# Pair products of 24 fields: another order of pairs and loads, and larger chunks of W

## The edit

The order of the pairs is new. Fields 0 to 4 are loaded twice, with fields 5 to 16 in between: first the pairs among fields 17 to 23, then those of fields 0 to 4 among themselves and with 17 to 23, then those of 5 to 16 with 17 to 23 and among themselves, and at last those of the reloaded fields 0 to 4 with 5 to 16. By this plan 224 pairs leave in coupled stores; the last six always go alone. A page that came free less than six pairs ago is not taken for a field while another is free. Fields are asked for ten pairs ahead instead of eight. W comes in 46 chunks of six pairs with two slots instead of 69 chunks of four with three, and on ScalarE's queue a chunk is issued ahead of the fields of the same pair, at the third pair of a chunk. There are 29 field loads instead of 28.

```diff
@@ -8,18 +8,23 @@
 BLOCK = 512
 HALF = 1024
 PAGES = 24
-STREAMED = 5
+
+TWICE = 5
+EARLY = 7
 X_SLOTS = 5
-W_CHUNK = 4
-W_SLOTS = 3
+W_CHUNK = 6
+W_SLOTS = 2
 SPLIT_SLOTS = 5
 
 POOL_BLOCKS = (0, 1, 3)
 DVE_BLOCK = 2
-X_AHEAD = 8
+X_AHEAD = 10
 
 ENOUGH_FREE = 8
 
+RESTED = 6
+SINGLE_AT_END = 6
+
 
 class Plan:
 
@@ -27,32 +32,36 @@
 
 
 
+
+
     def __init__(self, fields):
-        s = STREAMED
-        rows = [(i, list(range(i + 1, s))) for i in range(s - 1)]
-        rows += [(i, list(range(max(i + 1, s), fields))) for i in range(fields - 2, -1, -1)]
+        twice, early, between = range(TWICE), range(fields - EARLY, fields), range(TWICE, fields - EARLY)
+        rows = [(i, list(early)[i - fields + EARLY + 1:], 1) for i in reversed(early[:-1])]
+        rows += [(i, list(twice)[i + 1:] + list(early), 1) for i in reversed(twice)]
+        rows += [(i, list(early) + list(range(i + 1, fields - EARLY)), 1) for i in reversed(between)]
+        rows += [(i, list(between), 2) for i in reversed(twice)]
         self.rows = rows
-        self.pairs = [(i, j) for i, js in rows for j in js]
+        self.pairs = [(i, j) for i, js, _ in rows for j in js]
         assert sorted(self.pairs) == [(i, j) for i in range(fields) for j in range(i + 1, fields)]
         self.row_of, self.first, self.last = [], [], []
-        for r, (_, js) in enumerate(rows):
+        for r, (_, js, _) in enumerate(rows):
             self.first.append(len(self.row_of))
             self.row_of += [r] * len(js)
             self.last.append(len(self.row_of) - 1)
 
         n = len(self.pairs)
+
         end_of_use = {}
         for q, (i, j) in enumerate(self.pairs):
-            end_of_use[j] = q
-
+            end_of_use[j, 1] = q
+        for r, (i, _, nth) in enumerate(rows):
+            end_of_use[i, nth] = max(self.first[r], end_of_use.get((i, nth), 0))
 
 
         loads = [[] for _ in range(n + 1)]
-        loads[0] += [(f, 1) for f in range(s)] + [(fields - 1, 1), (fields - 2, 1)]
-        for r in range(s, len(rows)):
-            i = rows[r][0]
-            if i != s - 1:
-                loads[self.first[r] - X_AHEAD].append((i, 2 if i < s else 1))
+        loads[0] += [(fields - 2, 1), (fields - 1, 1)]
+        for r, (i, _, nth) in enumerate(rows[1:], 1):
+            loads[max(0, self.first[r] - X_AHEAD)].append((i, nth))
         self.loads = loads
 
 
@@ -62,45 +71,45 @@
         self.page_stores = []
 
         stores, last_store = [0] * PAGES, [None] * PAGES
-        gone, freed = {}, {}
+        gone, freed, free_since = {}, {}, [-RESTED] * PAGES
         self.load_after, self.load_freed, self.piece_after = {}, {}, []
 
         def take(k):
             free.remove(k)
             return k
 
-        def for_field():
-            alone = [k for k in free if k ^ 1 not in free]
-            return take((alone or free)[0])
+        def for_field(q):
+            rested = [k for k in free if q - free_since[k] >= RESTED]
+            alone = [k for k in rested if k ^ 1 not in free]
+            return take((alone or rested or free)[0])
+
+        def put_back(k, q):
+            free.append(k)
+            free_since[k] = q
 
         for q in range(n):
             if q:
                 for page in gone.pop(q - 1, ()):
-                    free.append(page)
+                    put_back(page, q)
                     freed[page] = q
                 if not self.joined[q - 1]:
-                    free.append(self.piece_page[q - 1])
+                    put_back(self.piece_page[q - 1], q)
                 elif q % 2 == 0:
-                    free += self.piece_page[q - 2:q]
+                    for page in self.piece_page[q - 2:q]:
+                        put_back(page, q)
             for f, nth in loads[q]:
-                page = for_field()
+                page = for_field(q)
                 self.field_page[f, nth] = page
                 self.load_after[f, nth] = last_store[page]
                 self.load_freed[f, nth] = freed.pop(page, 0)
-                if f >= s:
-                    at = end_of_use[f]
-                else:
-
-                    splits = [self.first[r] for r, (i, _) in enumerate(rows) if i == f]
-                    at = splits[-1] if nth == 2 or f == s - 1 else max(splits[0], end_of_use.get(f, 0))
-                gone.setdefault(at, []).append(page)
+                gone.setdefault(end_of_use[f, nth], []).append(page)
             if q % 2 and self.joined[q - 1]:
                 page = self.piece_page[q - 1] + 1
                 self.joined.append(True)
             else:
                 low = [k for k in free if k % 2 == 0 and k + 1 in free]
                 enough = len(free) >= ENOUGH_FREE and low != []
-                self.joined.append(enough and q % 2 == 0 and q + 1 < self.first[-1])
+                self.joined.append(enough and q % 2 == 0 and q + 1 < n - SINGLE_AT_END)
                 page = take(low[0]) if self.joined[q] else take(free[0])
                 if self.joined[q]:
                     take(page + 1)
@@ -116,8 +125,7 @@
 
     def row_load(self, r):
 
-        i = self.rows[r][0]
-        return (i, 2 if r > STREAMED - 1 and i < STREAMED - 1 else 1)
+        return (self.rows[r][0], self.rows[r][2])
 
     def loaded(self, f, nth):
 
@@ -313,12 +321,12 @@
             for q in range(PAIRS):
                 if q + SPLIT_SLOTS - 1 < PAIRS:
                     round_w(q + SPLIT_SLOTS - 1)
+                c = q // W_CHUNK + W_SLOTS
+                if q % W_CHUNK == 2 and c < CHUNKS:
+                    load_w(c)
                 if q:
                     for f, nth in plan.loads[q]:
                         load_x(f, nth)
-                c = q // W_CHUNK + W_SLOTS
-                if q % W_CHUNK == 1 and c < CHUNKS:
-                    load_w(c)
                 r = plan.row_of[q]
                 if r + 1 < ROWS:
                     early = max(plan.first[r], plan.last[r] - 1)
@@ -338,7 +346,8 @@
                                         x_hi[g % X_SLOTS][:].bitcast(f32), ALU.subtract).then_inc(x_split_dve, 1)
 
             split_x(0, DVE_BLOCK)
-            landed = set()
+
+            landed = {plan.rows[0][0]}
             for q in range(PAIRS):
                 r = plan.row_of[q]
                 if r + 1 < ROWS and q == plan.last[r]:
```

## What the kernel has to compute

```python
# x: (2048, 24, 128), W: (276, 128, 128)
pairs = np.array(list(itertools.combinations(range(F), 2)), dtype=np.int32)
pi, pj = (pairs[:, 0], pairs[:, 1])
xi = x[:, pi, :]
xj = x[:, pj, :]
p = jnp.einsum('bpe,pef->bpf', xi, W) * xj
```

## Where the time went without the edit

| what | before |
| --- | --- |
| time, median of three runs (lowest, highest) | 818.65 us (818.63, 819.86) |
| the profiled execution's own time | 818.45 us |
| its span | 816.5 us |
| busy: TensorE matmul / VectorE | 770.3 us (94%) / 678.4 us (83%) |
| busy: GpSimd / ScalarE | 240.7 us (29%) / 147.5 us (18%) |
| moved by DMA | 337.47 MB, mean 413 GB/s |
| chain of work that ended last | PE 50%, DMA 35%, DVE 10% |
| stores: single / coupled | 167 of 1024 KB / 54 of 2048 KB |
| loads: fields of 1024 KB / W of 256 KB | 27, and one in four parts / 69 |

### One profiled run, no edit

One profiled execution on the slowest core, in us unless ns is written; L12 is line 12 of the kernel. 1 busy time (PEld: TensorE's weight loads), 2 busy tenths in 40 slices (PEclk: granted clock), 3 DMA queues, 4 the chain that ended last, 5 costly groups with the idle time before them and its releaser, 6 DMA issues.

```text
span 816.5 us, 9245 instructions
## 1 busy us (share of the span) xinstructions
PE 770.3 (94%) x3312; PEld 621.6 (76%) x3312; DVE 678.4 (83%) x581; ACT 147.5 (18%) x385; POOL 240.7 (29%) x361
## 2 busy tenths in 40 slices
PE   6999999999998999899989999999999999999995
PEld 4778788887776777677767877888778788787884
DVE  3999789988786979696969869899799798896995
ACT  3542221122110121111102111121110210212110
POOL 4884343333131322231313122131221411312210
PEclk9999999999999999999999999999999999999998
DMA  8999999999999999999999999999999999999997
GB/s 348 431 428 426 431 426 425 430 427 427 427 432 428 427 428 426 420 425 417 404 416 379 411 405 385 424 408 417 394 409 425 414 411 411 419 419 392 409 425 324
DMA packets 46845, 337.47 MB, mean 413 GB/s; under 512 B 5200, under 2 KB 5200, under 8 KB 15056
## 3 DMA queue, kind: packets, MB, share of 16 engines
q1 hardware_dynamic: 34272, 297.55, 87.1%
q10 hardware_dynamic: 12528, 39.33, 12.5%
HBM read 47.45 MB, written 289.41 MB: 413 GB/s over the span
## 4 chain that ended last, share of the span: by engine, by line
PE 50%; DMA 35%; DVE 10%; issue 2%; POOL 2%; ACT 0%; DVEq 0%; POOLq 0%
DMA out_dram<-pages 35%; PE prod_ps L265 17%; PE prod_ps L267 17%; PE prod_ps L266 17%; DVE pages L361 9%; POOL x_lo L229 1%; DVE x_lo L337 1%; DMA pages<-x_dram 0%; POOL w_lo L221 0%; DVE pages L366 0%; ACT x_hi L306 0%; DVEq L139 0%; POOLq L220 0%
## 5 line engine op out<-in xcount | busy, mean ns | idle before, releaser
L361 DVE TENSOR_TENSOR pages<-prod_ps,pages 128x1024 f32<-128x1024 f32 x550 | 646.6, 1218 | 113.7 <-DMA out_dram<-pages 90.0
L265 PE MATMUL prod_ps<-x_hi,w_hi 128*128 128x512 f32 x1104 | 437.3, 396 | 37.4 <-DVE pages L361 15.9
L267 PE MATMUL prod_ps<-x_hi,w_lo 128*128 128x512 f32 x1104 | 432.6, 392 | 0.0
L266 PE MATMUL prod_ps<-x_lo,w_hi 128*128 128x512 f32 x1104 | 432.4, 392 | 0.0
L221 POOL TENSOR_TENSOR w_lo<-w_sb,w_hi 128x128 fp32r<-128x128 f32 x276 | 132.3, 482 | 521.6 <-ACT w_hi L293 509.7
L265 PEld LDWEIGHTS prod_ps<-x_hi,w_hi 128*128 128x128 f32 x1104 | 208.7, 189 | 100.0 <-issue 34.4
L267 PEld LDWEIGHTS prod_ps<-x_hi,w_lo 128*128 128x128 f32 x1104 | 208.7, 189 | 44.4
L266 PEld LDWEIGHTS prod_ps<-x_lo,w_hi 128*128 128x128 f32 x1104 | 209.1, 189 | 41.4
L293 ACT CAST w_hi<-w_sb 128x128 fp32r<-128x128 f32 x276 | 81.4, 299 | 616.4 <-PE prod_ps L267 603.5
L229 POOL TENSOR_TENSOR x_lo<-pages,x_hi 128x512 fp32r<-128x512 f32 x81 | 109.6, 1356 | 32.5 <-ACT x_hi L306 30.3
L306 ACT CAST x_hi<-pages 128x512 fp32r<-128x512 f32 x108 | 66.6, 621 | 29.8 <-PE prod_ps L267 15.2
## 6 DMA issues: line engine op xcount, KB each, us to landing
out_dram<-pages SPq DMA_DIRECT2D x167, 1024.0 KB, 9.5
out_dram<-pages SPq DMA_DIRECT2D x54, 2048.0 KB, 19.2
pages<-x_dram ACTq DMA_DIRECT2D x21, 1024.0 KB, 12.0
w_sb<-w_dram ACTq DMA_DIRECT2D x66, 256.0 KB, 9.7
pages<-x_dram SPq DMA_DIRECT2D x6, 1024.0 KB, 13.0
pages<-x_dram SPq DMA_DIRECT2D x4, 256.0 KB, 4.1
out_dram<-pages SPq DMA_DIRECT2D x4, 256.0 KB, 7.1
w_sb<-w_dram SPq DMA_DIRECT2D x3, 256.0 KB, 7.6
```

Of the source, the lines that this page charges most:

```text
L265: nc.tensor.matmul(prods[:, cols(b)], hi[:], x_hi[g % X_SLOTS][:], start=True, stop=False)
L266: nc.tensor.matmul(prods[:, cols(b)], hi[:], x_lo[g % X_SLOTS][:], start=False, stop=False)
L267: nc.tensor.matmul(prods[:, cols(b)], lo[:], x_hi[g % X_SLOTS][:], start=False, stop=True).then_inc(prod_ready, 1)
L361: nc.vector.tensor_tensor(page[k][:, half], prod_ps[q % 2][:, half], src[:, half], ALU.mult).then_inc(piece_done, 1)
```

## Forecast, written ahead of the run

The prediction took DMA to bound the kernel over most of its span: 149 us for single pairs and 621 us for the rest, with start and tail, 806 us, plus 2 us outside, less 3 us: 805 us, between 797 and 815 us.

## Measured

New time over old: 1.0079, so slower.

| | before | changed |
| --- | --- | --- |
| time, median (lowest to highest) | 819.25 us (818.63 to 819.9) | 825.71 us (824.94 to 826.52) |
| ratio to before, 95% interval | | 1.0079 [1.0064, 1.0094] |
| span of the profiled execution | 816.5 us | 823.1 us |
| moved by DMA | 337.47 MB | 338.50 MB |
| coupled / single stores | 54 / 167 | 112 / 51 |

The plan did what it was drawn up for: 112 coupled stores, 29 field loads, 46 chunks of W. But TensorE and VectorE end where they ended before, and the last bytes go out later: the span ends 14.7 us after VectorE's last product, against 7.8 us before.

A forecast was written before the change was run, and what follows sets the result against it.

The forecast's parts named there:

- the first 20 us and the tail: Start and end of the span: the first 20 us carry 6.9 MB and the last 16.5 us 5.0 MB, as before.
- 61 MB of pairs with single stores at 409 GB/s: The 52 pairs still stored singly, with their W and fields: some 61 MB at 409 GB/s, 149 us.
- all the rest at 428 GB/s: The remaining 265.6 MB, at the rate read from 20 to 340 us before the change: 621 us.
- a shorter list of fields at the start: Fewer fields ahead of the first store may save a few us; one of two reasons for going 3 us lower.
- Its first point: Over most of the span the DMA engines bound the kernel, at a share of 1.01.
- the sum: Whole kernel, bytes over DMA rates: 806 us, and 2 us outside the span, 808 us.
- the field loads spread out: Fourteen field loads fell into the first 340 us before; afterwards one comes every 7 to 18 pairs.
- The extra field load: One field load more over the whole kernel: 1.05 MB on 337.47 MB, so 338.5 MB.
- The other side: Two W slots and longer-held pages make W or a field late; TensorE stands half a us per chunk, near 824 us; slower: 0.11.
- The forecast TensorE floor: Lower limit from TensorE at 2.77 us a pair: 30 pairs in 100 us, 246 more, 8 us of tail, some 790 us.

## Afterwards

### Why the prediction was wrong

The prediction added up bytes. It took the first 20 us and the tail as before, 61 MB of pairs with single stores at 409 GB/s and all the rest at 428 GB/s. That gave 808 us, from which it took 3 us, among other reasons for a shorter list of fields at the start. It forecast 805 us (797 to 815), faster with a chance of 0.79. Measured were 825.7 us, 0.8% slower than before. Its first point was right: DMA sets the end. In the changed kernel VectorE's last product stands at 808.4 us, where it stood before (808.7 us), and the span ends 14.7 us later, against 7.8 us before.

**The main cause.** From 20 to 40 us the changed kernel moved 306 GB/s, the kernel before 433. The new order opens with short rows that need one new field each, six fields are asked for at the start, and the next only ten pairs ahead; the first coupled store waits for two products. With nothing asked of them, the DMA engines stood still for about 3 us at 21 us and were underfed up to 40 us: the first hole. Asking for the fields of the early rows 24 pairs ahead instead of 10, and changing nothing else, brought that stretch to 429 GB/s and the time from 825.7 to 820.05 us: 5.7 of the 6.5 us between before and after (5.2 us by the ratios to the kernel before, 1.0015 against 1.0079). The same edit on a kernel whose coupled stores are taken up again later gave 819.2 us after 824.2, so 4.9 us. The step that failed is that the sum let everything from 20 us to the tail run at 428 or 409 GB/s, as though work were always queued. It had the field loads spread out, and fewer of them at the start, as a gain. But the kernel before asked for twelve fields by pair 17 and had no such hole.

**The gain was mis-sized.** The sum priced single stores at 409 GB/s and coupled ones at 428. With no coupled store at all the kernel took 823.3 us, 2.4 us less than the changed one, where these prices ask for some 29 us more, and moved 421 GB/s from 200 to 400 us where the changed kernel moved 427. So 409 GB/s was not the price of a single store. It came from 400 to 800 us of the kernel before, and in that stretch single stores reached 424 GB/s from 500 to 520 us. Two things held the mean down. At times no more was asked for: from 500 to 560 us TensorE ran without a gap, and at its pace of 2.715 us a pair (442 matmuls in 100 us in the changed kernel) a pair's product and W, 1.114 MB, ask for only 410 GB/s. But with the field loads counted the stretch moved 163.65 MB for 141 pairs, which would be some 427 GB/s at that pace, so this cannot be all of it. VectorE also waited 48 us there for pages, TensorE stood for 11 us, and some stretches of 10 us fell to between 341 and 360 GB/s. How the loss divides between the two is not shown. The DMA share did not show it: it stood at 1.01 both at 412 and at 428 GB/s. For the 116 pairs newly coupled, some 136 MB with their W and fields, 421 against 427 GB/s is worth 4.5 us, where the sum's two rates make it 14.8 us; both are estimates from these rates. The extra field load, 1.05 MB at 427 GB/s, takes 2.5 us of that back. These 10.3 us too many, 5.7 us of the first hole and the 3 us taken off the sum make 19 of the 20.7 us between forecast and measured.

**The stretch with few pages.** The sum took 149 us at 409 GB/s for the pairs that still go alone. From 400 to 700 us the changed kernel moved 414, 399 and 397 GB/s in steps of 100 us. There is a second hole of about 6 us at 610 us, where coupled stores begin again: the plan counts a page as free while its store is still under way, VectorE waited 6.1 us for one, and the first coupled store then needed two products. This was a further error of the sum, but at most a small part of the lost time. Taking the coupled stores up twelve pairs later closed the hole (413 GB/s instead of 289 from 600 to 620 us) and gave 824.2 us against 825.7, ranges overlapping. With single stores from there to the end it was closed as well (418 GB/s), and the time was 824.7 us. With the coupled stores taken up later and the early fields asked for earlier, it was 819.2 us against 820.05 with the early fields alone. Both together are even with the kernel before: 1.0003 [0.9993, 1.0013].

**The part that lands last.** Why the second hole is nearly free while the first is not can be read from the landings of the sixteen parts of each transfer. The sum prices bytes at the mean rate of sixteen engines, but a store ends with its last part, and for that it has no term. At 21 us all engines stand still. At 610 us the share is 0.08, where one engine of sixteen is 0.0625: the late parts of the last single stores are still under way, and the very last lands at 613.4 us, just when the next store is sent. So what is latest loses no time in that hole. Without the hole it ends nearly as late, alone. Closing the second hole alone brought the median part of the last store forward from 819.4 to 813.6 us, but its last part only from 822.6 to 821.2 us; filling the first alone brought them to 814.1 and 817.7 us. With both holes closed fifteen parts had landed by 809.8 us, near the 806 us at which the sum ends the span, and the sixteenth landed at 817.3 us, after a tail at a share of 0.07. In the kernel before these were 814.0 and 816.0 us. In each of the last eight stores of the run with both holes closed one part comes 7.5 to 7.6 us behind the fifteenth. That it is one and the same engine throughout is argued and not shown, since the trace does not number the engines. The Trainium skill ("DMA: Bandwidth & Descriptors", the section on why a DMA increments its semaphore by 16) says that a transfer runs on up to 16 engines that finish independently; these tails agree, with 7.5 us between the fifteenth part and the sixteenth.

**The other side, as forecast,** was W arriving late in two slots, half a us per chunk, near 824 us. (Half a us for each of 46 chunks is 23 us; what 824 us adds them to is not said.) The time came out close to that, by another way: ScalarE waited 0.3 us in all for W, and with the W chunks and slots put back as before the kernel took 825.2 us. The forecast TensorE floor of some 790 us was not tested by any run, as none came near it; its 2.77 us a pair was a pace with gaps, for from 620 to 800 us the changed kernel ran without one at 2.72 us (795 matmuls).

What stays open is why one part comes to lag behind the others, and so whether the rest of the forecast gain could be had by a plan that lets it catch up.

### What to carry to other kernels

Before a stretch's GB/s is taken as the price of a transfer form, see whether work was queued throughout it; a rate in which the engines at times asked for no more, or waited for pages, is no price, and here a busy share of 1.01 did not tell the cases apart (412 and 428 GB/s). When loads are moved towards the time of their use in a kernel that is bound by DMA, look at the first tens of microseconds: what was asked for early may have been all that kept the engines full there. A hole in the mean of sixteen engines gives back little if the latest of them works on through it, so look at the share in steps of one or two microseconds, and at the landings, before promising its length back.

### What the runs showed of the hardware

The parts of one transfer drift apart while the queue stays full. The trace records sixteen landings for each transfer; from their median to the last, averaged over the transfers of a stretch, the changed kernel shows 0.7 us in the first 50 us, 4.8 us from 300 to 325 us and 8.2 us from 525 to 575 us, then 2.1 us from 625 to 650 us, after the hole. In the two kernels whose coupled stores are taken up later, and which have no hole there, it is 5.2 and 5.6 us from 625 to 650 us. As a store's page comes back only with the last part, 8 us of lag is the time of more than three single stores at 421 GB/s (2.5 us each) in a ring that by the plan has five pages left for products just then. The kernel before shows the same rise, 4.8 us from 300 to 325 us and 7.5 us from 350 to 425 us, and then, with single stores and dips in its rate, 3.3 to 3.8 us from 500 to 725 us. The cause of the drift was not looked into.

Doubling a store from 1 MB to 2 MB brought 421 to 427 GB/s with the queue full. The Trainium skill ("DMA: Bandwidth & Descriptors", Rules for kernel authors) asks for at least 1 MiB a transfer for the highest bandwidth; these runs agree that little is left beyond that.
